# Token norms with pair buffers, a linear attention in one row of 32 groups, and row products for two orders at once

### What does this kernel compute?

```python
# layer 1, up to the scan: B = 4, H = 64, Wf = 33, DI = 384, four orders K = 4, R = 12, N = 16
xf = jnp.fft.rfft2(x, axes=(1, 2), norm='ortho')
x1 = jnp.stack([xf.real, xf.imag], axis=4).reshape(B, H, Wf, 2 * C)
xz = x1 @ in_proj_w.T
xc, z = jnp.split(xz, 2, axis=-1)
xc = silu(depthwise_conv_3x3(xc) + conv_b)
x_hwwh = jnp.stack([x_hw, x_wh], axis=1)                          # image order, transposed order
xs = jnp.concatenate([x_hwwh, jnp.flip(x_hwwh, -1)], 1)           # and both reversed
x_dbl = jnp.einsum('bkdl,kcd->bkcl', xs, x_proj_w)                # 12 + 16 + 16 = 44 rows for each order
dts, Bs, Cs = jnp.split(x_dbl, [R, R + N], axis=2)

# layers 2 and 3, the MLP (q_mul rounds to 5 exponent and 2 mantissa bits, q_acc to 5 and 10)
t = t + _L2_ffn_ref(_ln_t(t), W1, b1, W2, b2)                     # 96 -> 384 -> 96
_qlinear = lambda x, W, b: q_acc(q_acc(q_mul(x) @ q_mul(W).T) + q_mul(b))

# layer 3, the attention: no softmax, 6 heads of 16, N = 4096 tokens
qkv = _ln_t(t) @ Wqkv + bqkv
attn = jnp.einsum('bhnd,bhmd->bhnm', q, k) * D ** (-0.5)
t = t + jnp.einsum('bhnm,bhmd->bhnd', attn, v).reshape(B, N, E) @ Wff + bff
```

### What was edited?

`gated_branch`: F becomes two tiles, one for each half, loaded a batch ahead; the row product takes two orders at once, with weights of 108 columns (44, 20 zeros, 44), in six chunks of 11 or 10 image rows; the evictions write into the order's place, so the copy in between goes; the split runs on 108 partitions, twice a batch and not four times. `PairNorm` has two buffers of z, mean, deviation and reciprocal; the square root of a group is issued one group earlier, and VectorE normalizes group i + 2 ahead of the statistics of group i + 3. `quantized_mlp` uses it, with eight x and o buffers for four. `linear_attention` is one unrolled row of 32 groups, in which the output of group i - 10 is made beside the states of group i.

```diff
 def gated_branch(...):
-        F = t.sb("F", [128, 32, 96])
+        F = [t.sb(f"F{i}", [128, 32, 96]) for i in range(2)]
...
                 def load(b, half):
-                    sp.wait_ge(cols_mm, START + b * 16 + half * 8)
+                    sp.wait_ge(cols_mm, START + b * 16 - 16 + half * 8 + 8)
...
                 def rows(b):
                     pe.wait_ge(u_made, START + b * 3 + 3)
-                    for k in range(4):
+                    for k in range(2):
                         for c in range(RC):
...
                             for m in range(3):
-                                mm = nc.tensor.matmul(psM[c % 2][0:M, 0:RW], wx[:, m, k, :], u[:, m, c * RW:(c + 1) * RW],
+                                mm = nc.tensor.matmul(psM[c % 2][0:MP, 0:(ROWS[c + 1] - ROWS[c]) * WF], wx[:, m, k, :], u[:, m, x],
                                                       start=m == 0, stop=m == 2)
...
-                                nc.scalar.activation((rest if k else val)[q][:, c * RW:(c + 1) * RW],
-                                                     psM[c % 2][0:M, 0:RW], ACT.Copy).then_inc(val_made, 1)
+                                for j in range(2):
+                                    o = j * GAP
+                                    ins = nc.scalar.activation(
+                                        in_image_order(val[q][o:o + M, :], 2 * k + j)[:, ROWS[c]:ROWS[c + 1], :],
+                                        psM[c % 2][o:o + M, 0:(ROWS[c + 1] - ROWS[c]) * WF].rearrange("p (h w) -> p h w", w=WF), ACT.Copy)
+                                ins.then_inc(val_made, 1)
...
-                            if k:
-                                nc.scalar.activation(rows_of(val[q][:], k), order(rest[q][:], k), ACT.Copy).then_inc(in_order, 1)
-                                act.wait_ge(in_order, START + b * 3 + k)
-                            nc.scalar.activation(parts[q][:, 0, :], val[q][0:32, :], ACT.Copy).then_inc(hi_made, 1)
+                            nc.scalar.activation(parts[q][:, 0, :], val[q][:], ACT.Copy).then_inc(hi_made, 1)

+class PairNorm:
+    def stats(self, dve, i, q, x):
+        dve.wait_ge(self.aggr_made, START + i * 4)
+        for j in range(4):
+            nc.vector.bn_stats(self.st[:, j, :], x[:, j, :]).then_inc(self.stats_made, 1)
+        dve.wait_ge(self.dev_made, START + i - 1)
+        dve.wait_ge(self.z_made, START + i * 4 - 4)
+        dve.wait_ge(self.stats_made, START + i * 4 + 4)
...
+    def normalize(self, dve, i, q, x):
+        dve.wait_ge(self.dev_made, START + i + 1)
+        dve.wait_ge(self.z_made, START + i * 4 - 4)
+        nc.vector.reciprocal(self.rstd[:, q, :], self.dev[:, q, :]).then_inc(self.rstd_made, 1)
+        dve.wait_ge(self.rstd_made, START + i + 1)
+        dve.wait_ge(self.z_turned, START + i - 1)
...

 def quantized_mlp(...):
-    XB = 4
+    XB = 8
...
-                        if more > 2:
-                            ln.scalar(act, i + 2)
+                        if more > 3 or not last:
+                            ln.scalar(act, i + 3, (g + 3) % 2)
...
-                        if more:
-                            stats(b, g + 2)
-                            ln.normalize(dve, i + 2, x[:, (g + 2) % XB])
+                        if g + 2 < GROUPS or not last:
+                            ln.normalize(dve, i + 2, g % 2, x[:, (g + 2) % XB])
+                        if g + 3 < GROUPS or not last:
+                            stats(b, g + 3)

 def linear_attention(...):
+    OUT = 10
+    I = BATCHES * GROUPS
...
+            def _(pe):
...
+                turn(0)
+                for i in range(I + OUT):
+                    b, g = i // GROUPS, i % GROUPS
+                    if i + 1 < I:
+                        turn(i + 1)
+                    if i < I:
+                        project(i)
+                    if 1 <= i < I + 1:
+                        sum_states(i - 1)
+                    if i >= OUT:
+                        out(i - OUT)
+                    if g == 1 and 1 <= b <= BATCHES:
...
+                        nc.tensor.matmul(psP[0:96, 0:96], vk[:], wff[:], start=True, stop=True).then_inc(mix_mm, 1)
...
+            def _(act):
...
+                for i in range(I):
+                    if i + 1 < I:
+                        turned(i + 1)
+                    queries(i)
+                    if i + 3 < I:
+                        ln.scalar(act, i + 3, (i + 3) % 2)
...
+            def _(dve):
...
+                for i in range(I + OUT):
+                    b, g = i // GROUPS, i % GROUPS
+                    if i < I:
+                        keys(i)
+                    if i + 2 < I:
+                        normalize(i + 2)
+                    if i + 3 < I:
+                        stats(i + 3)
...
+                    if i >= OUT:
+                        out(i - OUT)
...
```

More of the change, by code:

```diff
@@ L1369, in gated_branch @@
 def gated_branch(nc, f_in, table_in, win_in, cpar_in, wx_in, u_out, z_out, b_out, bc_out, r_out):
-    M = 44
+    M, GAP, MP = 44, 64, 108
     ZB = 4
+    ROWS = (0, 11, 22, 33, 44, 54, 64)
+    RC = len(ROWS) - 1
     CP, NP = 8 * WF, 8
@@ L1386, in gated_branch @@
         zt = t.sb("zt", [128, ZB, CP])
-        val, rest = [t.sb(f"val{i}", [M, LF]) for i in range(2)], [t.sb(f"rest{i}", [M, LF]) for i in range(2)]
-        parts = [t.sb(f"parts{i}", [32, 3, LF], BF16) for i in range(2)]
+        val, rest = [t.sb(f"val{i}", [MP, LF]) for i in range(2)], [t.sb(f"rest{i}", [MP, LF]) for i in range(2)]
+        parts = [t.sb(f"parts{i}", [MP, 3, LF], BF16) for i in range(2)]
         psF = [t.ps(f"psF{i}", (96, 4, 2, WF)) for i in range(2)]
@@ L1438, in store_rows @@
                 def store_rows(b):
-                    for k in range(4):
[L1440 to L1444, removed]
+                    for j in range(2):
+                        sp.wait_ge(lo_made, START + b * 2 + j + 1)
+                        for k in (2 * j, 2 * j + 1):
+                            o = k % 2 * GAP
+                            sp.dma_start(r_out[b, k], val[j][o + 32:o + 44, :]).then_inc(stored[j], 16)
+                            sp.dma_start(bc_out[b, k], val[j][o:o + 32, :]).then_inc(stored[j], 16)
+                            for i in range(3):
+                                sp.dma_start(b_out[b, k, 32 * i:32 * i + 32, :], parts[j][o:o + 32, i, :]).then_inc(stored[j], 16)
                 load(0, 0)
                 load(0, 1)
+                load(1, 0)
+                load(1, 1)
                 store_z(0)
-                load(1, 0)
                 with sp.Fori(0, 2) as b:
                     store_u(b)
-                    load(b + 1, 1)
+                    load(b + 2, 0)
+                    load(b + 2, 1)
                     store_z(b + 1)
-                    load(b + 2, 0)
                     store_rows(b)
                 store_u(2)
-                load(3, 1)
                 store_z(3)
@@ L1516, in _ @@
                 act.wait_ge(cleared, START + 1)
+                act.wait_ge(val_cleared, START + 2)
                 def project(b):
@@ L1545, in make_u @@
                             act.wait_ge(u_stored, START + b * 48)
-                            act.wait_ge(rows_mm, START + b * 4 * RC)
+                            act.wait_ge(rows_mm, START + b * 2 * RC)
                         nc.scalar.activation(u[:, m, :], acc[:, m, :], ACT.Silu, bias=cpar[:, m, 9:10]).then_inc(u_made, 1)
                 def rows(b):
[L1551 to L1555, removed]
+                    for k in range(3):
+                        it, q = b * 2 + k, k % 2
+                        if k < 2:
+                            act.wait_ge(stored[q], START + b * 160)
@@ L1612, in _ @@
                         convolve(b + 1, m)
-                    for k in range(4):
+                    for k in range(2):
                         split(b, k)
-                for k in range(4):
+                for k in range(2):
                     split(3, k)
+            @block.gpsimd
+            def _(pool):
+                for i in range(2):
+                    nc.gpsimd.memset(val[i][:], 0.0).then_inc(val_cleared, 1)
 def gated_end(nc, y_in, z_in, mean_in, ln_in, wo_in, table_in, g_out):
@@ L1931, in tensor, with __init__, vector_setup, scalar @@
             mm = self.nc.tensor.transpose(psT[:, j, :], self.z[:, j, :], ident[:])
+        mm.then_inc(self.z_turned, 1)
+class PairNorm:
+    def __init__(self, nc, t):
+        self.nc = nc
+        self.st = t.sb("st", [128, 4, 6])
+        self.mv = t.sb("mv", [128, 2, 4, 2])
+        self.dev, self.rstd, self.eps = t.sb("dev", [128, 2, 4]), t.sb("rstd", [128, 2, 4]), t.sb("eps", [128, 1])
+        self.z = t.sb("z", [128, 2, 4, 96])
+        self.held = t.sb("held", [128, 1])
+        (self.stats_made, self.aggr_made, self.dev_made, self.rstd_made, self.z_made, self.eps_made, self.z_turned) = map(
+            t.sem, ("stats_made", "aggr_made", "dev_made", "rstd_made", "z_made", "eps_made", "z_turned"))
```

(147 more changed lines are left out.)

139 lines of the change are left out of this document (40 added, 99 removed).

### What did one profiled run look like?

The page is one execution under the profiler, slowest core; times in us unless marked ns, Lnnn a source line. Parts: engine busy times, 40 slices in busy tenths (PEclk is TensorE's granted clock), DMA queues, the critical chain, the costliest instruction groups (busy, mean ns, idle before and its releaser), DMA issues. The chain is left out here.

```text
span 15226.1 us, 151544 instructions
## 1 busy us (share of the span) xinstructions
PE 11083.8 (73%) x35656; PEld 5563.8 (37%) x35656; DVE 12227.0 (80%) x11212; ACT 6946.3 (46%) x8851; POOL 10830.2 (71%) x5782
## 2 busy tenths in 40 slices
PE   6647777777777777766577777777777777769766
PEld 3322222222222222244233333333333333547555
DVE  2349999999999999744599999999999999442455
ACT  6544444444444444434444444444444444413244
POOL 0019999999999999400499999999999999103300
PEclk6769999999999999767799998999999999857865
DMA  3347777778777787542366666666666666354511
GB/s 103 112 104 191 191 197 191 197 190 197 191 191 196 192 197 191 157 118 74 108 187 187 188 186 188 186 186 187 188 187 187 187 187 187 116 136 139 125 52 47
DMA packets 1052461, 2483.01 MB, mean 163 GB/s; under 512 B 290545, under 2 KB 389114, under 8 KB 1033794
## 3 DMA queue, kind: packets, MB, share of 16 engines
q1 hardware_dynamic: 1051585, 2473.45, 60.0%
HBM read 2234.19 MB, written 238.73 MB: 162 GB/s over the span
## 5 line engine op out<-in xcount | busy, mean ns | idle before, releaser
L791 POOL TENSOR_TENSOR l1s_p<-l1s_h,l1s_c 128x704 f32<-128x704 f32 x2304 | 3827.5, 1694 | 125.2 <-PE l1s_psY L630 95.8
L791 POOL TENSOR_TENSOR l0s_p<-l0s_h,l0s_c 128x1024 f32<-128x1024 f32 x1536 | 3579.3, 2350 | 68.5 <-PE l0s_psY L630 62.7
L630 PE MATMUL l1s_psY<-l1s_p,l1s_ident 128*128 128x512 f32 (+1 forms) x9216 | 3442.5, 508 | 99.1 <-DVE l1s_yacc L855 90.4
L630 PE MATMUL l0s_psY<-l0s_p,l0s_ident 128*128 128x512 f32 x6144 | 3197.9, 655 | 120.6 <-DVE l0s_yacc L855 108.6
L722 ACT ACTIVATE l1s_a<-l1s_dt,l1s_A 128x704 f32<-128x704 f32 x2304 | 1954.8, 849 | 2536.4 <-DVE l1s_h L844 2530.5
L722 ACT ACTIVATE l0s_a<-l0s_dt,l0s_A 128x1024 f32<-128x1024 f32 x1536 | 1713.2, 1116 | 2531.5 <-DVE l0s_h L844 2518.6
L630 PEld LDWEIGHTS l1s_psY<-l1s_p,l1s_ident 128*128 128x128 f32 x9216 | 1740.5, 208 | 1666.6 <-issue 1385.1
L844 DVE TENSOR_TENSOR_SCAN l0s_h<-l0s_a,l0s_h,l0s_b 128x1024 f32<-128x1024 f32 x936 | 2170.5, 2338 | 0.0
L844 DVE TENSOR_TENSOR_SCAN l1s_h<-l1s_a,l1s_h,l1s_b 128x704 f32<-128x704 f32 x1248 | 2061.2, 1670 | 0.0
L630 PEld LDWEIGHTS l0s_psY<-l0s_p,l0s_ident 128*128 128x128 f32 x6144 | 1262.1, 209 | 1548.8 <-issue 1257.1
L620 PE MATMUL l1s_psB<-l1s_Bt,l1s_selB 96*128 96x512 bf16 (+1 forms) x3744 | 912.0, 326 | 1187.7 <-DVE l1s_b L829 1095.3
(11 more groups left out here) (312 smaller groups left out, 15756.4 us busy)
## 6 DMA issues: line engine op xcount, KB each, us to landing
l1s_c<-bc SPq DMA_DIRECT2D x2304, 352.0 KB, 3.7
l0s_c<-bc SPq DMA_DIRECT2D x3072, 256.0 KB, 4.3
l1s_brow<-bc SPq DMA_DIRECT2D x432, 352.0 KB, 5.0
l0s_brow<-bc SPq DMA_DIRECT2D x576, 256.0 KB, 5.2
signs<-l0a_sg SPq DMA_DIRECT2D x32, 768.0 KB, 9.7
l0b_S<-signs SPq DMA_DIRECT2D x16, 1536.0 KB, 11.5
a<-l2b_A SPq DMA_DIRECT2D x16, 1536.0 KB, 5.1
l2c_A<-a SPq DMA_DIRECT2D x32, 768.0 KB, 9.1
```

The source lines that it names most:

```text
L630: mm = nc.tensor.matmul(psY[:, x:y], ident[:], p[:, n % PB, x:y], start=(n == 0), stop=(n == N - 1))
L791: nc.gpsimd.tensor_tensor(p[:, n % PB, :], h[:, n, :], c_[:, i % CB, :], ALU.mult).then_inc(p_made, 1)
```

### What were the times without the change?

| what | before |
|---|---|
| time, median of 3 runs | 15,229.78 us (15,206.82 to 15,231.22) |
| the profiled execution's own time / span | 15,228.22 / 15,226.1 us |
| mean granted TensorE clock | 0.858 |
| busy: PE / DVE / ACT / POOL | 73% / 80% / 46% / 71% |
| second layer's front (`l1b`), first to next stage's first transfer | 6,681 to 7,438 us: 757 us |
| first MLP (`l2e`) | 14,436 to 14,670 us: 234 us |
| attention (`l3a`) | 14,670 to 14,995 us: 325 us |
| second MLP (`l3b`) | 14,995 to 15,226 us: 231 us |

### What happened to the run time?

New time over old: 0.9713, so faster.

The kernel after takes 14,786.57 us (14,774.88 to 14,790.59, 4 runs); the kernel before took 15,224.14 us in the runs beside it. The ratio is 0.9713, with a 95% interval of 0.9696 to 0.9730: 438 us less.

What follows compares the result with a forecast made beforehand. Four stages sharing no time, VectorE's convolution first in the front, TensorE bounding the attention: front 250 us, attention 100, MLPs 60, together 410; 15,230 - 410 = 14,820 us, between 14,745 and 14,890.

Steps and rivals of the forecast that it cites:

- Rows of a batch: Second layer's front: two orders per product, 12 chunks for 24, half the conversions and subtractions; 52 us less a batch.
- The second F buffer: Second layer's front: a second buffer of F takes away the load stall of 11.3 us a batch.
- The attention: Attention stage, 325 us: one row of 32 groups leaves TensorE as bound, about 7 us a group; about 225 us.
- The MLP stages: Two MLP stages, 231 us each: z ready a group early saves 1.1 us, later h2 returns 0.2; 60 us together.
- The rival that was named: Attention: 42 steps around single PSUM buffers, 17.5 us each, 735 us; whole 15,230, or 15,270 with strided evictions; slower: chance 0.02.

### Why was the prediction right, and where it missed?

The forecast was 14,820 us with a range of 14,745 to 14,890, and 410 us less than before; measured were 14,786.6 us and 438 us less. The main cause of the measured gain is the second layer's front, 249 of the 438 us, and in it the making of two orders in one row product; with four single orders and their copies put back the kernel took 15,005.5 us and the front 713.5 us instead of 507.7.

**Rows of a batch: right.** The forecast was that half the chunks, conversions and subtractions would cut a batch's rows by 52 us, with VectorE's convolution setting when the split begins. Measured: 93.4 us became 39.3 us in one batch, 52 us less in each of the next two, and 47 us less in the last, for which about 50 were forecast. ScalarE waits 4.40 us for the first subtraction, which starts as the taps end. The forecast took 52 us from the time at which the batch would end; among what stood between the chunks it did not name two waits of ScalarE for stores, 6.14 and 6.02 us in that batch, which went too. The reordering copies, which it did name, carry little: evicting four single orders straight into place gave 29 us back, and the pairing 177 us.

**The second F buffer: right.** The forecast was 11 us a batch. With one F tile alone put back the stalls were 11.35 to 15.08 us again and the front 45.9 us longer.

**The attention: the size missed, and so did the bound.** The forecast was about 7 us a group on TensorE at the granted clock of 0.72, "less at a higher one", 225 us for the stage and 100 us saved; measured were 5.14 us a group, 201.8 us and 122.9 us saved. The step that failed is "one row of 32 groups with doubled buffers leaves TensorE as the bound". Two things stand in its place. First, the clock was higher: 0.90 over the stage and 1.00, which is the level of 2.4 GHz, over the 82 us of its steady part, behind a head of 75 us at 0.84. TensorE's busy time fell from 211.9 to 150.6 us with the same 968 recorded matmuls. The row has a part in this: with the outputs made batch by batch again the clock was 0.79. The Trainium skill, "TensorE: Matmul & The Clock Gate", section Part 1, says that "the default state is throttled, and activity releases the throttle"; the attention's rows agree. What kept the clock up is not shown beyond that: the MLP stages stayed at 0.50 with TensorE busy for 150 of 200 us. Second, at that clock TensorE is not the bound but waits 0.80 us a group in a ring: VectorE adds the key bias of group i before it normalizes group i + 2, and TensorE wants that z ahead of the next queries and keys. Exchanging the two on VectorE brought the attention from 201.8 to 169.2 us and the kernel to 14,757.6 us. The normalization of group i + 2 was thus ahead in its buffers, but not in VectorE's order. That the stage came within 23 us of the forecast is in part luck, as the two misses pull apart: without the ring it lies 56 us below the forecast, and the ring gave 33 us back.

The 122.9 us split in half: with outputs made batch by batch again, but buffers and early z kept, the attention took 262.5 us. So the one row gave 60.7 us, by hidden outputs and the clock together; the other 62.2 us are buffers, early z and a clock of 0.79 for 0.72, which no run tells apart.

**The MLP stages: right, a little low.** The forecast was 1.1 us a group for the transposes' wait for z and 0.2 us given back to a later h2: 60 us for both stages. Measured: 68.4 us, 1.05 to 1.08 us a group. The wait for z went whole, ScalarE's wait fell from 1.81 to 0.45 us, and it then waits 0.56 us or less for h2. The clock had no part in it, at 0.50 before and after. This rests on the traces: no run takes the earlier z or the eight x and o buffers out by themselves.

**The rival that was named**, single PSUM buffers that make each of 42 steps a trip of 17.5 us around all engines, did not come about: there is a ring, but of 5.14 us. Its price was also added up wrongly: 735 us for 325 costs 410 us, against 310 us forecast from the other stages, which makes 15,330 and not 15,230 us, and 15,370 and not 15,270 us with the strided evictions.

### What carries over to other kernels?

When several small outputs are made one after another, put them into one product and one set of partitions before tuning any single step: 177 us of the front's gain came from that, waits for stores among them, 29 us from dropping copies, 46 us from one more load buffer. In a software pipeline over in-order engines, check for each engine which instruction stands ahead of the one that others wait for: a buffer lets work run ahead, but only the order of issue makes it do so (33 us for two exchanged lines). And price a stage that gets denser at both levels of TensorE's clock that its trace shows, as a range.

### What did the runs show of the hardware?

With four single orders evicted straight into place, an eviction of 44x363 from PSUM took 0.47 us in image order and 0.80 us in transposed order, where neighbours land 64 elements apart; in the kernel after, TensorE's 1.83 us a chunk covered the pair, 1.29 us. The Trainium skill, "SBUF — State Buffer", section Door 1: The DMA port swizzle, says that accesses which leave a 16-byte line pay a penalty, so that four f32 are the farthest free stride; these rows agree in direction.

In the MLP stages TensorE was busy 150 of 200 us after the change and 149 of 234 us before, and the granted clock was 0.50 both times; in the attention's steady part it was busy 69.5 of 82 us at 1.00. The forecast had used the attention's mean clock of before, 0.72, which is a mixture of the two levels: the same pair of query products took 1.10 to 2.02 us there. With the outputs made batch by batch again the mean was 0.79, in the one row 0.90.

The same work can run at either level. With the outputs made batch by batch, groups with the same instructions and the same wait of 1.70 us for z took 5.15 us each at 1.00, three in a row in the second batch; in the third batch each had its transposes and queries at 0.50 and ended at 1.00, and took 6.84 us. Between them lay the outputs, 13.94 us busy in 14 us at 0.51. No run shows what decides it.
